# Causal attention pipelined by pairs of heads, a reordered head of the relative attention, and a 32-bit last down product

## Chip, cores and metric

The kernel runs as one program on all 8 cores of one Trainium2 chip. Cores 0 to 3 are one die, 4 to 7 the other. Each core does half the tokens of one of four batch items in the second layer; the first layer's attention is done on both cores of a pair, for all 512 tokens. Nothing is exchanged between cores. The metric is the device time of the slowest core, in microseconds.

## Reference

Two layers, each an attention and a mixture of experts, each behind a layer norm with a modulation (shift, gain, gate) made from a vector `c`:

```python
h = layernorm(x) * (1 + ca) + sa
x = x + ga * attention(h)
h = layernorm(x) * (1 + cb) + sb
x = x + gb * experts(h)
```

`x` is (4, 512, 128) in float32. The parts that the change touches:

```python
# layer 0 attention: 16 heads of 8, causal
q = (x @ Wq).reshape(b, t, h, d) * scale; k = (x @ Wk)... * scale; v = (x @ Wv)...
dot = where(causal, einsum('bqhd,bkhd->bhqk', q, k), -inf)
out = einsum('bhqk,bkhd->bqhd', softmax(dot), v) @ Wo
# layer 0 experts: 8 experts of 256, top 2, and a shared one
y = sum_e (silu(x @ w1[e].T) * (x @ w3[e].T)) @ w2[e].T * combine[:, e]
# layer 1 attention: relative positions, 16 heads of 8
content = einsum('bihd,bjhd->bhij', q + u_bias, k)
pos = relative_shift(einsum('bihd,jhd->bhij', q + v_bias, p))
out = einsum('bhij,bjhd->bihd', softmax((content + pos) * dh**-0.5), v) @ Wo + bo
```

Layer 1's experts (64 of width 64, top 8 in groups, and a shared one) are not touched.

## The kernel before

The stages follow one another in blocks: layer norm, causal attention, layer norm, first experts, two layer norms, relative attention, layer norm, second experts, store. Each block writes a program for each engine by hand; each engine works through its own in order, and they meet in semaphores. So the order of calls in a block is the order of each engine's queue. The hidden state lies with its 128 features on the partitions.

**Causal attention** (`add_causal_attention`). The 16 heads are 4 groups of 4. A group's queries and keys are projected (L298, L303), rounded on ScalarE (L440, L445) and stacked on VectorE (L497, L505), where the low halves of 32-bit numbers take rows of their own so that products at reduced precision keep the digits. GpSimd spreads the keys over padded tiles (`pad_keys`), and splits expert weights in the background. A head's scores are made twice: `scores` makes queries by keys, from which VectorE takes each query's maximum (L516, `maximum`, two heads at once, for one tile of 128 queries, so 256 to 1024 elements). The maxima are turned on TensorE (`turn_maxima`, L337), added to the stacked queries (`add_maxima`, L523), and `key_scores` (L350, L352) makes keys by queries less the maximum, from which ScalarE makes the exponentials (L453). `values` (L362) multiplies by the values and ones, `copy_out`, `sums` (L370) and `normalise` (L528, L531) end the group.

The period is a group. `body(p)` on TensorE: turn the maxima of group p; two score steps of group p+1; the values of group p-1 (tiles 0 and 1); then 12 key units of group p, with the other six score steps of group p+1, the rest of the values, the sums of group p-1 behind unit 4, and the projections of group p+2 behind units 3 and 6 between them. VectorE: add the maxima, then eight maxima with the stacks and `normalise` between. The first group's scores stand ahead, each followed by three idle products (`keep_clock`, L67), which compute nothing that is used.

**Relative attention** (`add_relative_attention`). The 16 heads run one by one with the next heads' preparation beside them. Per head: `frequencies` (L723, L725) on TensorE, `rotate` on VectorE (L966), sums and rounding on GpSimd (L1038 to L1042), `diagonal` (L740) and `join` (L975, L977), `scores` (L750 and the three products at L692 to L694), `maximum` (L982), the exponential (L882), turning (L775, L887) and `values`. Ahead of the loop stand the projections of groups 0 and 1, `project_values` (L700), and the first three frequency steps. `project_values` writes the bank of the second group's queries, so it waits for ScalarE to have read them, which waits for `sum_positions(1)` on VectorE.

**First experts** (`add_gated_moe`). 18 units of 128 hidden rows. Each has three products of reduced precision up, twice, a gate, and three down (`lower`, L1227 to L1230), on a rounded copy of the hidden rows (ScalarE, L1300) and the rest (VectorE, L1321). The last unit's chain ends the stage.

Of the kernel before, what the change touches and what calls it, by code (L numbers as in the profile page):

```python
# [22 lines left out]
P = 128  # L23
# [12 lines left out]
HG = 4  # L36
# [188 lines left out]
def add_causal_attention(nc, xT, hT, vall, wqk, wv, wo, gate, k, keys, raw_split, start, background):  # L225
# [9 lines left out]
    with ExitStack() as ctx:  # L235
# [14 lines left out]
        HALF = NST // 2  # L250
# [16 lines left out]
        NS = 2 * NB  # L267
# [3 lines left out]
        def bank_of(u):  # L271

            pair, n = divmod(u, 6)
            return 2 * pair + n % 2, n // 2
# [18 lines left out]
        def _(pe):  # L293
            def project_queries(g):
                if g >= 2:
                    pe.wait_ge(qmax_ready, g - 1)
                    pe.wait_ge(k_stacked, g)
# [13 lines left out]
            def scores(g, s):  # L311
                pair, i = divmod(s, NB)
                if s == 0:
# [5 lines left out]
                wait_past(pe, max_ready, g * NS + s - 1)  # L319
                w = max(i + 1, 2) * P  # L320
                tile = slice(i * P, (i + 1) * P)
                for n, bank in enumerate(score_banks(s)):
                    h = 2 * pair + n
# [9 lines left out]
            def turn_maxima(g):  # L333
                pe.wait_ge(max_ready, NS * (g + 1))
                pe.wait_ge(k_stacked, min(g + 2, NG))
                for i in range(NB):
                    tr = pe.transpose(TURNED[:, i * P:(i + 1) * P], negmax[:, i, :], k["ident"])  # L337
                tr.then_inc(max_turned, 1)

            def key_scores(g, u):  # L340
                if u == 0:
                    pe.wait_ge(qmax_ready, g + 1)
                    pe.wait_ge(k_padded, HG * (g + 1))
                if g == 0:
                    pe.wait_ge(k_stacked, 2)
                wait_past(pe, exp_ready, g * NST + u - 1)
                h, kind = bank_of(u)
                bank = exp_bank(g * NST + u)
                for j, c in PARTS[kind]:
                    pe.matmul(bank[:, c:c + T - j * P], keys[g * HG + h][:, j * P:(j + 1) * P], qmax[:, j * P:T], start=(c == 0), stop=False, skip_group_check=True)  # L350
# [4 lines left out]
            def values(g, j):  # L355
# [3 lines left out]
                pe.wait_ge(exp_ready, NST * g + HALF + 2 * (kind_of[j] + 1))  # L359
# [26 lines left out]
            def idle_products(p, count):  # L386
                if p == NG:
                    keep_clock(pe, k, ps[:, 0, :], count)

            def before():  # L390
# [5 lines left out]
                for s in range(NS):  # L396
                    scores(0, s)
                    keep_clock(pe, k, ps[:, 7, :], 3)

            def body(p):  # L400
                now, ahead, more, tail = p < NG, p + 1 < NG, p + 2 < NG, p > 0
# [5 lines left out]
                if tail:  # L407
                    values(p - 1, 0)
                    values(p - 1, 1)
                else:  # L410
                    project_values()
                for u in range(NST):
                    if now:
                        key_scores(p, u)
                    if tail:
                        if u == 1:
                            values(p - 1, 3)
                            values(p - 1, 2)
                        elif u == 4:
                            idle_products(p, 6)  # L420
                            sums(p - 1)
                            idle_products(p, 6)
                    if ahead and u in (2, 4, 5, 6, 7, 8):
                        scores(p + 1, (2, 4, 5, 6, 7, 8).index(u) + 2)
                    if more and u == 3:
                        project_queries(p + 2)
                    if more and u == 6:
                        project_keys(p + 2)
# [7 lines left out]
        def _(act):  # L436
# [10 lines left out]
            def exp(g, u):  # L447
                n = g * NST + u
# [1342 lines left out]
```

## Time and profile before

| | |
|---|---|
| runs before: median of 3 | 299.54 us (299.19 to 300.46) |
| profiled execution: its time | 297.48 us |
| span of its slowest core (core 0) | 295.7 us |
| spans of the other cores | 290.9 to 293.6 us |
| TensorE busy, share of the span | 264.0 us, 89% |
| VectorE, ScalarE, GpSimd busy | 176.4, 147.1, 128.9 us |
| causal attention, first projection to last output | 14.8 to 88.6 us |
| first experts | 97.3 to 144.9 us |
| relative attention, from its first product | 155.8 us on |

Times inside the profile count from the start of the span of the core named, core 0 where none is. A busy time is the sum of an engine's instructions; matmuls overlap each other, so a busy TensorE may be waiting in part. The granted clock is the share of TensorE's full 2.4 GHz that it was given in a stretch; 0.50 is the lower level of 1.2 GHz.

### The profile page before, as it was taken

To read this page: it belongs to the slowest core of one execution; us is meant where nothing else is said; L and a number is where in the kernel's file an instruction comes from. 1 tells how busy PE (TensorE), PEld (TensorE's weight loads), DVE (VectorE), ACT (ScalarE), POOL (GpSimd) and SP (SyncE) were. 2 spreads that over 40 slices of the span, in tenths; PEclk is the share of its full clock that TensorE was granted. 3 is DMA by queue.
4 is the path that set the end of the run, shared out by engine and by line. 5 is a ranking of instruction groups with operands and counts; after the bars stand their busy time and mean duration, and the time that the engine had idled before them with its cause. 6 is when DMAs were issued, how large, how long until landed. Compare 5 with 4: busy or idle time off the path is not lost. (4 is left out here: it accounts for less than half of the span.)

```text
span 295.7 us, 4952 instructions; the slowest of 8 cores (290.9 to 295.7 us)
## 1 busy us (share of the span) xinstructions
PE 264.0 (89%) x1730; PEld 200.4 (68%) x1730; DVE 176.4 (60%) x420; ACT 147.1 (50%) x274; POOL 128.9 (44%) x186
## 2 busy tenths in 40 slices
PE   1597989798998599999888699999999999889996
PEld 0444655565566488888565477788989895689794
DVE  1738573746026578999665364577868662461663
ACT  1630545534745354455454333774656653658910
POOL 9434978589702499300222383246867600010000
PEclk9999999999999979999999655999999999999999
DMA  6384223222000423000007000000000000000000
GB/s 144 118 197 127 73 71 94 89 73 71 18 2 0 144 71 89 1 2 1 19 17 297 7 1 0 0 3 2 0 3 1 2 0 2 0 2 0 0 3 18
DMA packets 5768, 13.03 MB, mean 44 GB/s; under 512 B 1776, under 2 KB 3184, under 8 KB 5616
## 3 DMA queue, kind: packets, MB, share of 16 engines
q1 hardware_dynamic: 5744, 12.72, 14.4%
q8 instruction: 14, 0.23, 0.3%
q14 instruction: 10, 0.08, 0.1%
HBM read 12.59 MB, written 0.13 MB: 43 GB/s over the span
## 5 line engine op out<-in xcount | busy, mean ns | idle before, releaser
L453 ACT ACTIVATE cau_pT<-cau_ps 128x512 f32<-128x512 f32 (+1 forms) x48 | 24.3, 528 | 29.5 <-PE cau_ps L352 29.2
L982 DVE CUSTOM_DVE_ANT_0 rel_ps<-rel_ps,rel_diag 128x512 f32<-128x512 f32 x32 | 22.3, 700 | 20.1 <-PE rel_ps L694 19.0
L516 DVE TENSOR_REDUCE cau_negmax<-cau_ps 128x2 f32<-128x256 f32 (+3 forms) x32 | 25.7, 822 | 12.7 <-PE cau_ps L330 12.5
L882 ACT ACTIVATE rel_probs<-rel_ps,rel_negmax 128x512 f32<-128x512 f32 x32 | 21.9, 689 | 18.5 <-DVE rel_negmax L982 18.1
L1235 PE MATMUL m_ps<-h_hi,up_hi 128*128 128x512 f32 (+1 forms) x70 | 24.7, 353 | 0.0
L887 ACT COPY rel_pT<-rel_ps 128x512 f32<-128x512 f32 x31 | 18.1, 583 | 13.1 <-PE rel_ps L775 13.1
L1236 PE MATMUL m_ps<-h_lo,up_hi 128*128 128x512 f32 (+1 forms) x70 | 24.0, 343 | 0.0
L1237 PE MATMUL m_ps<-h_hi,up_lo 128*128 128x512 f32 (+1 forms) x70 | 24.0, 343 | 0.0
L1587 POOL TENSOR_TENSOR up_lo<-raw,up_hi 128x512 fp32r<-128x512 f32 (+1 forms) x18 | 22.5, 1252 | 1.4
L775 PE MATMUL rel_ps<-const,rel_probs 128*128 128x128 f32 x128 | 20.1, 283 | 0.1
L740 PE MATMUL rel_ps<-pe,rel_g 128*128 128x132 f32 x128 | 19.0, 296 | 0.0
L1300 ACT CAST m_hid_hi<-m_hidden 128x512 fp32r<-128x512 f32 x18 | 11.2, 621 | 13.6 <-DVE m_hidden L1339 11.1
L740 PEld LDWEIGHTS rel_ps<-pe,rel_g 128*128 128x128 f32 x128 | 17.4, 208 | 0.3 <-issue 0.2
L1387 PE MATMUL m_ps<-m_hidden,down 128*128 128x256 f32 x64 | 16.7, 383 | 0.6 <-DVE m_hidden L1445 0.6
L775 PEld LDWEIGHTS rel_ps<-const,rel_probs 128*128 128x128 f32 x128 | 15.3, 145 | 2.2 <-issue 0.6
L1445 DVE TENSOR_TENSOR m_hidden<-m_ps,m_acts 128x512 f32<-128x512 f32 x16 | 11.0, 691 | 6.9 <-PE m_ps L1401 5.6
L1578 POOL CAST up_hi<-raw 128x512 fp32r<-128x512 f32 (+1 forms) x18 | 12.9, 716 | 5.0 <-DMA raw<-in_up 3.3
L1321 DVE TENSOR_TENSOR m_hid_lo<-m_hidden,m_hid_hi 128x512 fp32r<-128x512 f32 x18 | 13.7, 764 | 1.9 <-ACT m_hid_hi L1300 0.7
L1237 PEld LDWEIGHTS m_ps<-h_hi,up_lo 128*128 128x128 f32 x70 | 13.4, 192 | 1.6
L1236 PEld LDWEIGHTS m_ps<-h_lo,up_hi 128*128 128x128 f32 x70 | 13.5, 193 | 1.4
L1235 PEld LDWEIGHTS m_ps<-h_hi,up_hi 128*128 128x128 f32 x70 | 13.4, 192 | 1.4
L1310 ACT ACTIVATE m_acts<-m_ps 128x512 f32<-128x512 f32 x18 | 10.6, 596 | 7.2 <-PE m_ps L1237 7.1
(298 smaller groups left out, 691.3 us busy)
## 6 DMA issues: line engine op xcount, KB each, us to landing
raw<-in_up SPq DMA_DIRECT2D x8, 512.0 KB, 3.7
down<-in_down SPq DMA_DIRECT2D x1, 2176.0 KB, 9.2
wqk<-in_wqk SPq DMA_DIRECT2D x2, 512.0 KB, 6.2
raw<-in_down SPq DMA_DIRECT2D x2, 512.0 KB, 3.5
wmod<-in_wmod SPq DMA_DIRECT2D x2, 384.0 KB, 6.4
const_own<-in_own SPq DMA_DIRECT2D x1, 522.0 KB, 5.5
raw<-in_pe SPq DMA_DIRECT2D x1, 512.0 KB, 3.2
raw<-in_wp SPq DMA_DIRECT2D x1, 512.0 KB, 3.5
```

The lines of the kernel that those rows point to most:

```text
L453: act.activation(pT[:, (g * HG + h) % NPT, kind * T:kind * T + w], exp_bank(n)[:, 0:w], ACT.Exp).then_inc(exp_ready, 1)
L516: ve.tensor_reduce(negmax[:, i, col:col + QW + 1:QW], ps[:, first:first + 2, 0:(i + 1) * P], AX_X, ALU.max, negate=True).then_inc(max_read ...
L740: mm = pe.matmul(DIAG[:, i, m * REG:(m + 1) * REG], g32[n % 3][:, lo:lo + P], pe_32[:, m, keys], start=True, stop=True, skip_group_check=True)
L775: tr = pe.transpose(bank[:, jj * TQ + i * P:jj * TQ + (i + 1) * P], probs[:, n % 2, i, j * P:(j + 1) * P], k["ident"])
L882: act.activation(probs[:, n % 2, i, :], S(i), ACT.Exp, bias=negmax[:, n, i:i + 1], scale=-1.0).then_inc(exp_ready, 1)
L887: act.copy(pT[:, n % NPT, 2 * half:2 * half + 2, :].rearrange("p j q -> p (j q)"), TURN).then_inc(copied, 1)
L982: ve.tensor_tensor_reduce(S(i), S(i), diag_of(n, i), -1.0, -NEG, ALU.add, ALU.min, negmax[:, n, i:i + 1]).then_inc(max_ready, 1)
L1235: pe.matmul(out, w_hi, h_hi, start=True, stop=False, skip_group_check=True)
L1236: pe.matmul(out, w_hi, h_lo, start=False, stop=False, skip_group_check=True)
L1237: return pe.matmul(out, w_lo, h_hi, start=False, stop=True, skip_group_check=True)
L1387: mm = pe.matmul(OUT, down[:, u, :], rows, start=(u == 0), stop=(u == NU1 - 1), skip_group_check=True)
L1587: pool.tensor_tensor(parts[n][1][:, to], src, rounded.bitcast(F32), ALU.subtract).then_inc(raw_split, 1)
```

## The change

1. Causal attention: the period becomes a pair of heads (eight periods, `NP`), with 6 key units each. Four score steps of the next pair stand in a period. `qmax` and `negmax` get a second buffer. The maxima are turned and added for each pair. In odd periods 1 and 3 the next group's projections and stacks come in; in even periods the group before gets its values, sums and `normalise`, which stands behind the second maximum. Only four score steps, rather than eight, stand ahead of the first turn.
2. Relative attention: TensorE gets 6, 6 and 8 idle products in place of 4; `frequencies(2)` and `project_values` move behind the first head's scores; VectorE sums the second group's positions before the first join, and stacks its positions and queries and adds the value bias in the first head's turn.
3. First experts: the last unit's hidden rows are no longer split, and its down product is one 32-bit product with weights of its own (`down_last`), loaded by one more DMA.

```diff
@@ causal attention
-        qmax = sb("qmax", [P, T], F32R)
-        negmax = sb("negmax", [P, NB, P])
-        NST = 3 * HG
+        qmax = [sb(f"qmax{i}", [P, T], F32R) for i in range(2)]
+        negmax = [sb(f"negmax{i}", [P, NB, P]) for i in range(2)]
+        NP = 2 * NG
+        NST = 6
...
-            for p in range(NG + 1):
+            for p in range(NP + 1):
                 body(p)
@@ TensorE
-            def turn_maxima(g):
-                pe.wait_ge(max_ready, NS * (g + 1))
-                pe.wait_ge(k_stacked, min(g + 2, NG))
+            def turn_maxima(p):
+                pe.wait_ge(max_ready, NB * (p + 1))
+                pe.wait_ge(k_stacked, min(2 + p // 2, NG))
...
-                for s in range(NS):
-                    scores(0, s)
+                for i in range(NB):
+                    scores(0, i)
                     keep_clock(pe, k, ps[:, 7, :], 3)
...
+                now, ahead, tail = p < NP, p + 1 < NP, p > 0 and p % 2 == 0
+                done = p // 2 - 1
                 if now:
                     turn_maxima(p)
                 if ahead:
                     scores(p + 1, 0)
+                if tail:
+                    values(done, 0)
+                    values(done, 1)
+                elif p == 0:
+                    project_values()
+                if ahead:
                     scores(p + 1, 1)
...
                 for u in range(NST):
                     if now:
                         key_scores(p, u)
+                    if tail and u == 1:
+                        values(done, 3)
+                        values(done, 2)
+                    if tail and u == 4:
...
+                        sums(done)
...
+                    if ahead and u in (2, 4):
+                        scores(p + 1, 1 + u // 2)
+                    if p in (1, 3):
+                        if u == 3:
+                            project_queries(2 + p // 2)
+                        elif u == 5:
+                            project_keys(2 + p // 2)
@@ VectorE
...
+                for i in range(NB):
+                    if p + 1 < NP:
+                        maximum(p + 1, i)
+                    if p in (1, 3):
+                        if i == 1:
+                            stack_queries(2 + p // 2)
+                        elif i == 3:
+                            stack_keys(2 + p // 2)
+                    if i == 1 and p > 0 and p % 2 == 0:
+                        normalise(p // 2 - 1)
@@ relative attention, TensorE
-            keep_clock(pe, k, S(2), 4)
+            keep_clock(pe, k, S(2), 6)
             diagonal(0)
-            project_values()
+            pe.wait_ge(q_stacked, 1)
+            keep_clock(pe, k, S(0), 6)
             frequencies(1)
-            frequencies(2)
+            keep_clock(pe, k, S(0), 8)
...
+                if n == 0:
+                    frequencies(2)
+                    project_values()
@@ relative attention, VectorE
+            sum_positions(1)
             join(0)
-            sum_positions(1)
-            add_value_bias()
-            stack_positions(1)
             rotate(1)
-            stack_queries(1)
             for n in range(NH):
...
                 maximum(n, 0)
                 if n == 0:
+                    stack_positions(1)
+                maximum(n, 1)
+                if n == 0:
                     rotate(2)
-                maximum(n, 1)
+                    stack_queries(1)
+                    add_value_bias()
@@ first experts
+                if u == NU0 - 1:
+                    pe.wait_ge(hidden_ready, NU0)
+                    pe.matmul(OUT, down_last, hidden[:, u % 2, :], start=False, stop=True, skip_group_check=True).then_inc(down_done, 1)
+                    return
...
-            round_hidden(NU0 - 1)
...
-            split_hidden(NU0 - 1)
...
+            sp.dma_start(down0_last[:], a["down0"][:, (NU0 - 1) * D:]).then_inc(late_loaded, 16)
```

## Rows read from the trace of the kernel before

**Rows 1.** Stretches of the causal stage, core 0: length, busy us by engine, granted clock.

```profile
28.93:81.69 52.76, 47.89 (x364) 30.50 (x364) 26.20 (x41) 27.45 (x55) 42.38 (x52) 1.00 0.23 68
58.33:71.69 13.36, 12.48 (x104) 8.13 (x105) 7.74 (x12) 6.30 (x13) 11.88 (x18) 1.00 0.18 47
```

**Rows 2.** Timeline, VectorE, causal stage: start, duration, line, tiles, idle before.

```profile
23.84 1.55 DVE L516 TENSOR_REDUCE cau_negmax<-cau_ps 128x2 f32<-128x1024 f32 x2
...
35.52 0.75 DVE L497 SCALAR_TENSOR_TENSOR cau_qst<-cau_qhi,const,cau_ps 128x512 fp32r<-128x512 f32 x1 [0.99 <-ACT cau_qhi L440]
...
59.02 0.69 DVE L523 TENSOR_TENSOR cau_qmax<-cau_qst,cau_ps 128x512 fp32r<-128x512 f32 x1 [0.75 <-PE cau_ps L337]
...
66.13 0.35 DVE L531 TENSOR_TENSOR cau_onorm<-cau_ps,cau_recip 128x64 f32<-128x64 f32 x2
```

**Rows 3.** Timeline, TensorE, relative attention, core 0, same columns.

```profile
155.80 0.68 PE L706 MATMUL rel_ps<-hx,wqk 128*128 128x259 f32 x2 [0.30 <-PEq L134]
...
160.19 0.60 PE L67 MATMUL rel_ps<-idle 128*128 128x256 bf16 x4
160.62 1.09 PE L740 MATMUL rel_ps<-pe,rel_g 128*128 128x132 f32 x8
164.27 1.85 PE L700 MATMUL rel_ps<-wv,hx 128*128 128x128 f32 x8 [2.56 <-ACT rel_qhi L866]
...
168.01 0.76 PE L750 MATMUL rel_ps<-rel_kst,rel_qst 32*128 32x512 f32 x1
...
190.01 0.50 PE L750 MATMUL rel_ps<-rel_kst,rel_qst 32*128 32x512 f32 x1
```

**Rows 4.** A stretch of the relative attention, core 0; the granted clock reads 0.50.

```profile
176.00:180.00 4.00, 4.00 (x12) 2.74 (x12) 0.76 (x2) 2.25 (x5) 2.09 (x4) 0.50 0.00 0
```

**Rows 5.** Timeline, TensorE, relative attention, core 1.

```profile
157.67 0.68 PE L706 MATMUL rel_ps<-hx,wqk 128*128 128x259 f32 x2 [0.30 <-PEq L134]
...
177.12 0.50 PE L750 MATMUL rel_ps<-rel_kst,rel_qst 32*128 32x512 f32 x1
...
187.61 0.50 PE L750 MATMUL rel_ps<-rel_kst,rel_qst 32*128 32x512 f32 x1
```

**Rows 6.** Timeline, TensorE, causal stage, core 0.

```profile
31.07 0.48 PE L350 MATMUL cau_ps<-cau_qmax,up_hi 128*128 128x512 f32 x1
...
33.78 1.08 PE L298 MATMUL cau_ps<-h,wqk 128*128 128x512 f32 x2
...
34.85 0.71 PE L328 MATMUL cau_ps<-up_hi,cau_qst 128*128 128x512 f32 x2
...
65.14 0.66 PE L370 MATMUL cau_ps<-const,cau_o 128*128 128x128 f32 x4
```

**Rows 7.** Groups by shape, 14 to 88 us: count, busy us, mean ns, idle before.

```profile
L453 ACT ACTIVATE cau_pT<-cau_ps 128x512 f32<-128x512 f32 x32 | 18.8, 599 | 26.5 <-PE cau_ps L352 26.2
...
L516 DVE TENSOR_REDUCE cau_negmax<-cau_ps 128x2 f32<-128x1024 f32 x8 | 9.8, 1221 | 0.1
...
L516 DVE TENSOR_REDUCE cau_negmax<-cau_ps 128x2 f32<-128x768 f32 x8 | 7.7, 957 | 10.1 <-PE cau_ps L330 10.1
...
L505 DVE SCALAR_TENSOR_TENSOR cau_kst<-cau_khi,const,cau_ps 128x512 fp32r<-128x512 f32 x4 | 3.0, 745 | 2.6 <-ACT cau_khi L445 2.6
```

**Rows 8.** Timeline, GpSimd, head of the relative attention, core 0.

```profile
161.49 0.73 POOL L1042 TENSOR_TENSOR rel_glo<-rel_g,rel_ghi 128x258 fp32r<-128x258 f32 x1
```

**Rows 9.** Timeline, end of the first experts, core 0.

```profile
142.17 0.62 ACT L1300 CAST m_hid_hi<-m_hidden 128x512 fp32r<-128x512 f32 x1 [1.36 <-DVE m_hidden L1339]
...
143.56 0.50 PE L1230 MATMUL m_ps<-m_hid_lo,down_hi 128*128 128x512 f32 x1
```

**Rows 10.** View of all cores: span and mean granted clock of one core.

```profile
core 1: 293.3 us, clock 0.971
```

**Rows 11.** First experts, core 0: TensorE behind the router.

```profile
103.23 1.12 PE L1139 MATMUL m_ps<-const,r_stack 128*128 128x128 f32 x4 [2.06 <-DVE r_stack L1222]
```

**Rows 12.** The stretch behind the router, core 0; the granted clock reads 0.68.

```profile
104.00:108.00 4.00, 4.00 (x14) 3.25 (x13) 2.66 (x4) 2.42 (x6) 3.72 (x4) 0.68 0.41 122
```

More of the change, by code:

```diff
@@ L309, in project_values, with scores @@
                 mm.then_inc(v_done, 1)
-            def scores(g, s):
-                pair, i = divmod(s, NB)
-                if s == 0:
+            def scores(p, i):
+                g, s = group_of(p), NB * p + i
+                if i == 0:
                     pe.wait_ge(q_stacked, g + 1)
@@ L318, in scores @@
                         pe.wait_ge(k_padded, HG * (g + 1))
[L319 removed]
+                wait_past(pe, max_ready, s - 1)
                 w = max(i + 1, 2) * P
                 tile = slice(i * P, (i + 1) * P)
[L322 to L323 removed]
+                for h, bank in zip(heads_of(p), score_banks(s)):
                     if g == 0:
@@ L414, in body @@
                         key_scores(p, u)
[L415 to L428, printed above, removed]
+                    if tail and u == 1:
+                        values(done, 3)
+                        values(done, 2)
+                    if tail and u == 4:
+                        if p == NP:
+                            keep_clock(pe, k, ps[:, 0, :], 6)
+                        sums(done)
+                        if p == NP:
+                            keep_clock(pe, k, ps[:, 0, :], 6)
+                    if ahead and u in (2, 4):
[5 more added lines that the diff above has]
+                            project_keys(2 + p // 2)
             periods(before, body)
@@ L474, in body @@
             def body(p):
-                now, more, tail = p < NG, p + 2 < NG, p > 0
                 for u in range(NST):
-                    if now:
+                    if p < NP:
                         exp(p, u)
-                    if u == 2 and tail:
-                        copy_out(p - 1)
-                    if u == 3 and more:
-                        round_queries(p + 2)
-                    if u == 6 and more:
-                        round_keys(p + 2)
+                    if u == 2 and p > 0 and p % 2 == 0:
+                        copy_out(p // 2 - 1)
+                    if p in (1, 3):
+                        if u == 3:
+                            round_queries(2 + p // 2)
+                        elif u == 5:
+                            round_keys(2 + p // 2)
                     if u == 1 and p == 0:
@@ L542, in before @@
                 stack_keys(0)
-                for s in range(NS):
-                    maximum(0, s)
-                    if s == 2:
+                for i in range(NB):
+                    maximum(0, i)
+                    if i == 0:
                         stack_queries(1)
-                    if s == 4:
+                    if i == 2:
                         stack_keys(1)
             def body(p):
-                now, ahead, more, tail = p < NG, p + 1 < NG, p + 2 < NG, p > 0
-                if now:
+                if p < NP:
                     add_maxima(p)
-                for s in range(NS):
-                    if ahead:
-                        maximum(p + 1, s)
-                    if more and s == 2:
-                        stack_queries(p + 2)
-                    if more and s == 5:
-                        stack_keys(p + 2)
-                    if tail and s == 2:
-                        normalise(p - 1)
+                for i in range(NB):
+                    if p + 1 < NP:
+                        maximum(p + 1, i)
+                    if p in (1, 3):
+                        if i == 1:
[4 more added lines that the diff above has]
+                        normalise(p // 2 - 1)
             periods(before, body)
@@ L574, in pad_keys @@
                     pool.wait_ge(k_padded, g * HG + h + 1)
-            pool.memset(negmax[:], 0.0).then_inc(zeroed, 1)
+            for tile in negmax:
+                pool.memset(tile[:], 0.0).then_inc(zeroed, 1)
             tasks = background(pool)
-            pool.wait_ge(zeroed, 1)
+            pool.wait_ge(zeroed, 2)
             pad_keys(0)
@@ L1240, with add_gated_moe @@
 LAG = 3
-def add_gated_moe(nc, xP, h, h_hi, h_lo, gate_w, bias, gate, w_hi, w_lo, down_hi, down_lo, select, mod_next, k, start):
+def add_gated_moe(nc, xP, h, h_hi, h_lo, gate_w, bias, gate, w_hi, w_lo, down_hi, down_lo, down_last, select, mod_next, k, start):
     with ExitStack() as ctx:
```

86 lines of the change are left out of this document (40 added, 46 removed).

## Prediction

> **What bounds the kernel now.** I read the page's slices first, then all cores, then the three stages that the change touches as timelines of TensorE and of VectorE, and the first experts' end. The kernel is one chain of stages. TensorE looks busy nearly everywhere, so the question in each stage is which wait ends last.
>
> In the causal stage, from the first turn of the maxima at 28.93 to the last values at 81.69, four groups take 52.76 us and TensorE is busy for 47.89 of them at full clock, with small waits only [rows 1]. One group period runs from turn to turn, 58.33 to 71.69. Inside it, VectorE is a queue in program order: it adds the maxima, reduces, normalises the group before, and reduces again [rows 2]. With eight score steps to a period, the reductions behind a late normalise still have half a period of exponentials beside them.
>
> In the relative attention, TensorE stands for 2.56 us before the value product (164.27, waiting for the second group's queries on ScalarE) [rows 3]. After it the granted clock reads 0.50, the 1.2 GHz level [rows 4]. From the first product of the stage to the fourth head's scores, core 0 needs 190.01 - 155.80 = 34.2 us, core 1, where the clock came back earlier, 187.61 - 157.67 = 29.9 [rows 3, 5].
>
> **Causal attention, step by step.** Eight pair periods replace four group periods. The products, exponentials and reductions stay the same in number. Four more turns and four more additions come in, 0.69 us each [rows 2] plus the transposes. What changes most is what stands between a turn and the next turn. I count each pair period from the start of its turn.
>
> The additions end 1.4 us after a turn (59.02 + 0.69 - 58.33) [rows 1, 2], so the first key product stands at 1.45 or later. The last reduction of a pair, 1.22 us, must end before the next turn, and only one small key unit lies on TensorE behind its scores.
>
> - Even periods 2, 4, 6. Up to the sums TensorE's queue holds just what it holds today in the third group (turn, two score steps, all values, key units 0 to 4, the third score step). Today the sums start at 65.14 - 58.33 = 6.8 [rows 1, 6]. I take 6.6, as the first score step waits some 0.2 us for keys there. Normalising ends 1.34 us behind the sums' start (66.13 + 0.35 - 65.14) [rows 2, 6], so at 7.95. In the new order it stands in front of the third and fourth maximum: + 0.96 + 1.22 [rows 7] + 0.06 = 10.2. Queued behind the normalise wait: both maxima, and behind them the turn and all of TensorE.
> - Periods 1 and 3. Key unit 0 at 1.45. From key unit 0 to the query product takes 33.78 - 31.07 = 2.71 [rows 6], so it starts at 4.16. The stacked queries are done 35.52 + 0.75 - 33.78 = 2.49 later [rows 2, 6], at 6.65. The third and fourth maximum wait behind this stack on VectorE: 8.85. Then the keys' stack, 0.745 [rows 7], for which the turn also waits: 9.6. The key product itself (1.08 us) and ScalarE's rounding fit before 8.85.
> - Period 5 has neither. Key unit 0 to the fourth score step is 34.85 - 31.07 = 3.78 less one projection, about 3.0. So it starts at 4.45, is ready at 5.3, and 1.22 more gives 6.6.
> - Period 0. The first key unit stands at 31.07 - 28.93 = 2.14 as today [rows 1, 6]. The copy of the values sits before the third exponential and the fourth score step follows near 5.2. Ready 6.05, turn at 7.4.
> - Period 7 has no scores ahead. 1.45 plus six exponentials at 0.6 at most [rows 7] with their hand-over: 5.2.
>
> Sum: 7.4 + 9.6 + 10.2 + 9.6 + 10.2 + 6.6 + 10.2 + 5.2 = 69.0 us, against 52.76.
>
> The stage starts earlier, since only four score steps stand before the first turn. VectorE has done three maxima and one stack by 23.84 [rows 2]. The new order does the same four, then one stack and the longest maximum: 23.84 + 0.745 + 1.22 = 25.8. With the waits between them filled it is 25.3. I take 25.5, that is 3.4 earlier. Net for the stage: 69.0 - 52.8 - 3.4 = **+12.8 us**. Bounds: if half of each late wait is covered, +7; with nothing gained at the start, +16. The removed idle products cost nothing here. The cover they gave is gone, though, and TensorE now stands for about 1.8 us before the first turn.
>
> **Relative attention.** Six idle products instead of four end 0.2 us later (0.43 us for four) [rows 3], so the diagonal runs from 160.84 to about 161.8. Six idle products 0.65, one frequency step 0.45 and eight idle products 0.87 lead to 163.8. The first scores start there rather than at 168.01: the last operand they need, GpSimd's low part, ends at 161.49 + 0.73 = 162.2 today [rows 8]. The value product moves behind them and no longer stops TensorE. GpSimd's padding for head 4 now waits for the positions stacked behind the first maximum, near 166.5, and the second head's sums queue behind it. They are ready near 168.9 and needed near 170, so this costs nothing, and 1 us if the cover is gone. The first head step I put at 5.9 us, from VectorE's queue of two maxima, two rotations, three stacks, the bias and a join. The bounds are 5.2 and 7.7: half of core 1's next two heads, 187.61 - 177.12 = 10.5 [rows 5], and today's step at the low clock. Those next two at full clock take 10.5. So the fourth head's scores come 163.8 - 155.8 + 5.9 + 10.5 = 24.4 us after the stage's first product, against 34.2 on core 0 and 29.9 on core 1: **-9.8 us and -5.5 us**.
>
> **Last unit of the first experts.** Today: rounding at 142.17, the last of three products ends at 143.56 + 0.50 = 144.06 [rows 9]. A 32-bit product of this shape takes 1.08 us [rows 6] and can start at 142.2, when the rounding starts today: 143.3, so **-0.8 us** (bounds -0.5 and -1.0). The extra load stands on SP's queue in the causal stage. Ahead of it are the next weight loads, which wait for GpSimd's splitting anyway: nothing, and a few tenths on a background that no one in this stage waits for if that cover is gone.
>
> **The sum.** Core 1: 293.3 + 12.8 - 0.8 - 5.5 = 299.8 [rows 10]. Core 0, the profile's span: 295.7 + 12.8 - 0.8 - 9.8 = 297.9. The slowest core becomes one like core 1. The profiled execution took 297.48 for a span of 295.7, 1.8 more, so 301.5 to 301.6. The median of the runs is 2.1 above that profile. A core that starts the relative stage as late as core 1 and stays at the low clock as long as core 0 would end at 293.3 + 4.3 + 1.8 = 299.4, which is the median. That second half is what the change takes away, so I add no offset.
>
> I add one thing. TensorE will stand for about 2 us at six places in the causal stage. Today a stand of 2.06 us behind the router [rows 11] is followed by a stretch at 0.68 of the clock: 4 x 0.32 = 1.3 us of product time lost [rows 12]. It need not follow every time. I take one and a half of them on the slowest core, 2 us. Forecast **303.5 us**.
>
> The Trainium skill (TensorE: Matmul & The Clock Gate, section HAM oscillation — how this bites in real kernels) describes a kernel whose products per tile are shorter than the wait behind them, so that the clock is cut again in every tile. By that rule each of the six stands would cost its cut, which is the first rival; the trace agrees for one stand of that length [rows 11, 12] and has the full clock where the waits are shorter [rows 1].
>
> **The rivals.**
> - The clock in the causal stage falls at most boundaries. For it: the router's stand. Against it: the cut does not follow every stand of this length. Six cuts at 1.3 us instead of one and a half: 301.5 + 8 = 309.5. Chance 0.18.
> - The relative stage still falls to the low level although the hole is filled. Then only the earlier first scores count, 168.01 - 163.8 = 4.2, and the slowest core is like core 0: 295.7 + 12.8 - 0.8 - 4.2 + 1.8 + 2 = 307. Chance 0.12.
> - No measurable change: the late waits cost half (+7 to +9) and the clock gain comes in full. 301.5 - 4 = 298 to 301. Chance 0.10.
> - Faster: the reductions hide behind exponentials and TensorE remains the bound in the causal stage. The place is the wait of each turn; it decides if a pair period stays under 7 us on average. Then the stage holds the 47.9 us of products, 8 us of small waits and turns, from 25.5: 81.4, no loss. With the other two parts: 293.3 - 0.3 - 0.8 - 5.5 + 1.8 = 288.5. Against it: the program order on VectorE. Chance 0.08.
>
> **The chances.** Forecast 0.52, with its own range 300.5 to 307. Half a per cent (1.5 us) is about what a measurement of this kernel can tell from no change, so 298.0 to 301.0 counts as the same. Slower: 0.52 + 0.18 + 0.12 = 0.82. Same 0.10, faster 0.08. The range 299 to 310 holds the forecast, both slower rivals, and a part of the third.
>
> **What would show it.** Right: turns on TensorE 9.5 to 10.5 us apart for periods 1 to 4 and 6, each following a 1024-element reduction or a key stack; TensorE idle about 2 us before them; the first turn near 25.5 and the last values near 94.5; clock 1.00 through the head of the relative attention; its value product behind the first scores. Wrong: periods under 7 us, which would mean that the sums or the query stack come earlier than their queue lets me see; or long stretches at 0.50 in either attention.

## Result, and the profile after

The changed kernel takes 312.37 us (median of 4 runs, 309.83 to 335.74) against 299.37 us in the same comparison, a ratio of 1.0381 [1.0242, 1.0521]. In some runs the cores of one die are slower together, whatever the kernel; such runs, here 314.56 and 335.74, are left out of the ratio, and below out of every ratio, median and range. The other two stand at 309.83 and 310.18, so 310.0 is what other kernels are compared with. The direction was forecast; the median lies 8.9 us above the forecast of 303.5 and above the range, which ended at 310, and the 310.0 still lies 6.5 above the forecast, at the end of the range. The profiled execution took 310.18.

The view of all cores comes first:

```profile
core 0: 308.4 us, clock 0.934
core 1: 307.7 us, clock 0.933
...
core 5: 302.6 us, clock 0.966
...
core 7: 301.1 us, clock 0.966
```

Before the change core 1 had 293.3 us at 0.971 [rows 10]; here the best mean clock of any core is 0.966, and the cores with the lowest clock have the longest spans.

The turns of the maxima on TensorE's timeline, core 0 (start, duration, line, tiles, idle before it and who ended the wait):

```profile
25.38 1.11 PE L336 MATMUL cau_ps<-const,cau_negmax 128*128 128x128 f32 x4 [1.55 <-DVE cau_negmax L517]
36.95 1.11 PE L336 MATMUL cau_ps<-const,cau_negmax 128*128 128x128 f32 x4 [0.87 <-DVE cau_negmax L517]
48.19 0.63 PE L336 MATMUL cau_ps<-const,cau_negmax 128*128 128x128 f32 x4 [1.65 <-DVE cau_kst L506]
...
58.01 0.66 PE L336 MATMUL cau_ps<-const,cau_negmax 128*128 128x128 f32 x4 [1.90 <-DVE cau_negmax L517]
...
97.26 0.66 PE L336 MATMUL cau_ps<-const,cau_negmax 128*128 128x128 f32 x4 [1.90 <-DVE cau_negmax L517]
102.89 4.40 PE L363 MATMUL cau_ps<-cau_pT,vall 128*32 128x512 f32 x32
```

The first turn is where it was expected, and the waits are the expected ones: a maximum or a key stack on VectorE. What was not expected is in the durations. The first two turns take 1.11 us instead of 0.66, and the last values 4.40 us. The same stretches by window, core 0 (length, busy time by engine, granted clock, DMA share, GB/s):

```profile
25.38:36.95 11.57, 10.59 (x45) 7.17 (x45) 3.99 (x5) 3.52 (x7) 10.49 (x13) 0.50 0.30 80
36.95:48.19 11.24, 9.19 (x40) 6.02 (x41) 5.22 (x7) 4.33 (x8) 0.33 (x2) 0.77 0.10 39
48.19:58.01 9.82, 7.92 (x72) 4.88 (x73) 4.33 (x8) 3.32 (x7) 8.92 (x12) 1.00 0.09 28
58.01:69.91 11.90, 10.10 (x41) 6.05 (x41) 5.05 (x7) 4.33 (x8) 2.94 (x4) 0.71 0.28 90
...
97.26:107.22 9.96, 8.79 (x52) 4.32 (x53) 0.69 (x1) 3.05 (x6) 0.00 (x0) 0.66 0.01 2
```

Core 7, whose clock held at first, gives the first pair period at the upper level:

```profile
25.13:32.80 7.67, 6.20 (x45) 4.34 (x45) 3.90 (x5) 3.32 (x7) 7.04 (x9) 1.00 0.29 79
```

Core 0 needs 11.57 us for the same period, all of it at 0.50 (the 1.2 GHz level), though TensorE is busy for 10.59 of them. In the whole causal stage [rows 1] showed 1.00.

VectorE's timeline, core 0, around the turns at 48.19 and 58.01:

```profile
45.27 2.08 DVE L517 TENSOR_REDUCE cau_negmax<-cau_ps 128x2 f32<-128x768 f32 x2
47.30 0.75 DVE L506 SCALAR_TENSOR_TENSOR cau_kst<-cau_khi,const,cau_ps 128x512 fp32r<-128x512 f32 x1
48.86 0.69 DVE L525 TENSOR_TENSOR cau_qmax<-cau_qst,cau_ps 128x512 fp32r<-128x512 f32 x1 [0.81 <-PE cau_ps L336]
...
55.31 0.26 DVE L530 RECIPROCAL cau_recip<-cau_ps 128x16 f32<-128x16 f32 x1 [3.19 <-PE cau_ps L371]
55.60 0.35 DVE L533 TENSOR_TENSOR cau_onorm<-cau_ps,cau_recip 128x64 f32<-128x64 f32 x2
55.87 2.08 DVE L517 TENSOR_REDUCE cau_negmax<-cau_ps 128x2 f32<-128x768 f32 x2
```

These are the two queues of the prediction. In an odd period two maxima and the key stack stand in front of the turn; in an even one the normalise waits for the sums (idle 3.19 us), and both late maxima wait behind it.

The relative attention on TensorE, core 0, which answers to [rows 3]:

```profile
178.28 0.68 PE L709 MATMUL rel_ps<-hx,wqk 128*128 128x259 f32 x2 [0.30 <-PEq L134]
...
186.38 0.50 PE L753 MATMUL rel_ps<-rel_kst,rel_qst 32*128 32x512 f32 x1
...
189.15 1.16 PE L703 MATMUL rel_ps<-wv,hx 128*128 128x128 f32 x8
...
202.69 0.50 PE L753 MATMUL rel_ps<-rel_kst,rel_qst 32*128 32x512 f32 x1
```

The fourth head's scores start 202.69 - 178.28 = 24.4 us after the first product, and 24.4 us after it on each of the eight cores. The value product takes 1.16 us instead of 1.85, and TensorE no longer stands in front of it. From 178 to 203 the granted clock reads 1.00; it was 0.50 in [rows 4].

The end of the first experts, core 0, which answers to [rows 9]:

```profile
164.69 0.68 DVE L1350 TENSOR_TENSOR m_hidden<-m_ps,m_scaled 128x512 f32<-128x512 f32 x1
165.43 1.13 PE L1280 MATMUL m_ps<-m_hidden,down_last 128*128 128x512 f32 x2
```

From the hidden rows, ready at 165.37, to the end of the product at 166.56 is 1.2 us. Before, the rounding starts as the rows are ready, and the chain takes 144.06 - 142.17 = 1.9 us [rows 9].

**Where the time went, core 0.** Values end at 102.89 + 4.40 = 107.29 instead of 81.69 + 2.36 = 84.05: +23.2. Relative attention -9.8, last down product -0.7. Sum +12.7, and the span grew by 308.4 - 295.7 = 12.7.

### The profile page after: what moved, and what is told of

It reads as the page before. It is cut to its first block and busy times, and to the rows that moved or that the text cites. A ratio compares the mean times of both kernels' runs of the same rounds, so it can differ in the third digit from the quotient of the medians.

```text
span 308.4 us, 5006 instructions; the slowest of 8 cores (301.1 to 308.4 us)
## 1 busy us (share of the span) xinstructions
PE 274.9 (89%) x1749; PEld 206.6 (67%) x1749; DVE 177.3 (58%) x423; ACT 146.7 (48%) x273; POOL 129.0 (42%) x187
## 5 line engine op out<-in xcount | busy, mean ns | idle before, releaser
L889 ACT ACTIVATE rel_probs<-rel_ps,rel_negmax 128x512 f32<-128x512 f32 x32 | 21.9, 688 | 13.2 <-DVE rel_negmax L989 12.7
L778 PE MATMUL rel_ps<-const,rel_probs 128*128 128x128 f32 x128 | 19.2, 274 | 0.1
L336 PE MATMUL cau_ps<-const,cau_negmax 128*128 128x128 f32 x32 | 6.6, 340 | 12.5 <-DVE cau_negmax L517 9.2
L743 PE MATMUL rel_ps<-pe,rel_g 128*128 128x132 f32 x128 | 17.2, 276 | 0.0
L1312 ACT CAST m_hid_hi<-m_hidden 128x512 fp32r<-128x512 f32 x17 | 10.5, 620 | 11.9 <-DVE m_hidden L1350 11.8
L778 PEld LDWEIGHTS rel_ps<-const,rel_probs 128*128 128x128 f32 x128 | 14.6, 140 | 2.1 <-issue 0.6
L743 PEld LDWEIGHTS rel_ps<-pe,rel_g 128*128 128x128 f32 x128 | 15.6, 190 | 0.1
L351 PE MATMUL cau_ps<-cau_qmax,up_hi 128*128 128x512 f32 (+3 forms) x32 | 14.9, 529 | 0.2
```

Source lines behind the costliest of these rows:

```text
L743: mm = pe.matmul(DIAG[:, i, m * REG:(m + 1) * REG], g32[n % 3][:, lo:lo + P], pe_32[:, m, keys], start=True, stop=True, skip_group_check=True)
L778: tr = pe.transpose(bank[:, jj * TQ + i * P:jj * TQ + (i + 1) * P], probs[:, n % 2, i, j * P:(j + 1) * P], k["ident"])
L889: act.activation(probs[:, n % 2, i, :], S(i), ACT.Exp, bias=negmax[:, n, i:i + 1], scale=-1.0).then_inc(exp_ready, 1)
```

## Experiments

The kernel before was measured again beside each group of experiments and stood at 297.7, 297.6, 297.8 and 297.7 us. Ratios are to it.

**The parts, each for itself.** First the kernel before with nothing but the causal attention of the change:

```diff
 # the kernel before, with
-            for p in range(NG + 1):
+            for p in range(NP + 1):
...
-                pe.wait_ge(max_ready, NS * (g + 1))
+                pe.wait_ge(max_ready, NB * (p + 1))
```

> The kernel before with the causal attention by pairs alone. Clock theory (the late maxima make TensorE stand before each turn; the stands themselves cost about 11 us, and the low granted clock that follows them about as much again): the relative attention keeps its old hole, so the whole is the changed kernel plus 5.5 to 9.8 us plus 0.8 us, 319 to 323 us, a ratio to before of 1.065 to 1.08. Rival (the parts work on each other, for example an earlier or later relative stage changes the clock of the causal one): clearly outside 1.06 to 1.085.

Measured: 319.9 us (two runs, 319.44 and 320.33), 22.2 above the kernel before. Then the reverse, the kernel after with the old causal attention:

```diff
 # the kernel after, with
-            for p in range(NP + 1):
+            for p in range(NG + 1):
```

> The changed kernel with the causal attention by groups as before. Forecast of the relative part and the down product: fourth head's scores 24.4 us after the stage's first product on every core, end of the first experts 0.8 us earlier, so 6 to 11 us less than before on the slowest core: 289 to 293 us, ratio 0.97 to 0.98. Rival (the gain of the relative part needs the shifted start that the pairs bring): clock at 0.50 in its head again and a ratio above 0.985.

Measured: 289.69 us (288.92 to 293.02), ratio 0.9743 [0.9681, 0.9805]. The causal part alone loses, and the rest wins 8.0 us by the medians. 22.2 - 8.0 = 14.2, against 310.0 - 297.7 = 12.3 for the whole change. The parts add to within 2 us.

The last down product by itself, with weights of its own (the rounding and the splitting of the last hidden rows go, as in the change):

```diff
 # the kernel before, with
...
+                if u == NU0 - 1:
+                    pe.wait_ge(hidden_ready, NU0)
+                    pe.matmul(OUT, down_last, hidden[:, u % 2, :], start=False, stop=True, ...)
+                    return
...
```

> The kernel before with the 32-bit last down product alone. Forecast: end of the first experts 0.8 us earlier on a core at full clock, no other difference, ratio 0.995 to 1.0, which the runs may not tell from no change. Rival (a 32-bit product is slower than the chain it replaces): the last product ends later than 1.9 us after the last hidden rows are ready.

Measured: 297.45 us (296.77 to 297.83, 10 runs), ratio 0.9993 [0.9969, 1.0017]. The time can't tell it from nothing. The trace can: on core 0 from hidden rows ready (142.64 + 0.68) to the product's end (143.38 + 1.13) is 1.2 us, as above, so 0.7 us less.

**The clock in the causal stage.** The stands in front of the turns are filled with idle products; no other wait changes:

```diff
 # the kernel after, with
+        FILL = (8, 14, 16, 14, 16, 8, 16)
...
-                    keep_clock(pe, k, ps[:, 7, :], 3)
+                    keep_clock(pe, k, ps[:, 7, :], 3 if i < NB - 1 else 15)
...
+                if now and ahead:
+                    keep_clock(pe, k, ps[:, 6 if p in (1, 3) else 7, :], FILL[p])
```

> The changed kernel with idle products in each stand of TensorE ahead of a turn (15 ahead of the first, 8 to 16 ahead of the others), sized to be shorter than the stand. Clock theory: granted clock 1.00 all through the causal stage, turns 7.7, 9.4, 9.8, 9.4, 9.8, 6.5, 9.8 us apart, whole 298 to 301 us, ratio 0.995 to 1.005. Rival (the low clock of the causal stage has another cause than the stands, such as the load of all cores or of the weight loading): clock stays low in places, 308 us or more; the idle products then only cost time.

Measured: 301.29 us (301.14 to 301.69, 3 runs), ratio 1.0114 [1.0082, 1.0147]: 8.7 us less than the changed kernel, with the same distances from turn to turn as the full clock gives. The causal stage of core 0, up to the last turn and behind it:

```profile
20.00:88.64 68.64, 65.18 (x512) 43.01 (x510) 35.30 (x55) 25.96 (x52) 47.05 (x60) 1.00 0.25 72
88.64:100.00 11.36, 10.20 (x64) 5.42 (x65) 0.69 (x1) 3.64 (x7) 0.00 (x0) 0.70 0.01 1
```

Up to 88.64 the window reads 1.00 on all eight cores. So the clock is the second loss, and it is large. The time stands 0.3 us above the range that I had expected. Behind the last turn there is a stand that I had left unfilled:

```profile
90.07 0.49 PE L352 MATMUL cau_ps<-cau_qmax,up_lo 128*128 128x512 f32 x1 [0.78 <-DVE cau_qmax L528]
```

The clock falls there on this core and on core 2, and on none of the other six, which have the same stand. These two end at 299.3 and 299.1 us, the others at 294.6 to 297.4. The filler did not delay the first turn: TensorE still waits 0.22 us in front of it, and it lies between 25.1 and 26.6 on the eight cores with filler as without.

With about half as many idle products, some 0.6 to 1.0 us of each stand stays:

```diff
 # the filled kernel, with
-        FILL = (8, 14, 16, 14, 16, 8, 16)
+        FILL = (4, 7, 8, 7, 8, 4, 8)
...
-                    keep_clock(pe, k, ps[:, 7, :], 3 if i < NB - 1 else 15)
+                    keep_clock(pe, k, ps[:, 7, :], 3 if i < NB - 1 else 9)
```

> The kernel after with about half as many idle products in the causal stands as in the filled kernel: 9 before the first turn and 4, 7, 8, 7, 8, 4, 8 before the next seven, so about 0.8 to 1.1 us of each stand stay. Theory A (any stand near 1 us can call the cut): the clock falls on several cores in the causal stage, the slowest core loses 3 to 8 us against the filled kernel, 304 to 310 us. Theory B (only the long stands call it): the clock stays at 1.00 as in the filled kernel, turns at the same distances, 300 to 302.5 us. The relative attention with a stand of 0.79 us left speaks for A.

Measured: 301.36 us (301.25 to 301.54), ratio 1.012 [1.0102, 1.0138]: the second theory. Core 0, with two turns and the window over the first seven:

```profile
52.26 0.66 PE L337 MATMUL cau_ps<-const,cau_negmax 128*128 128x128 f32 x4 [1.03 <-DVE cau_negmax L520]
...
87.83 0.66 PE L337 MATMUL cau_ps<-const,cau_negmax 128*128 128x128 f32 x4 [1.03 <-DVE cau_negmax L520]
89.27 0.50 PE L352 MATMUL cau_ps<-cau_qmax,up_lo 128*128 128x512 f32 x1 [0.78 <-DVE cau_qmax L528]
```

```profile
20.00:88.00 68.00, 58.83 (x459) 37.95 (x459) 35.24 (x54) 25.36 (x51) 46.78 (x60) 1.00 0.24 70
88.00:100.00 12.00, 10.83 (x71) 6.07 (x71) 1.30 (x4) 3.63 (x7) 0.00 (x0) 0.72 0.00 0
```

On the eight cores the clock fell after none of the 56 stands ahead of the first seven turns (0.61 to 1.03 us). It fell after the eighth on six cores of eight, where 1.02 to 1.03 us, a turn, and 0.78 us follow one another. So the half that stays costs nothing ahead of these seven turns, but a stand under 1 us is not safe everywhere: the 0.78 us alone was followed by a fall on two cores of the filled kernel.

**The chain on VectorE.** The normalise moves behind the fourth maximum, the query stack behind the third; nothing is filled:

```diff
 # the kernel after, with
-                        if i == 1:
+                        if i == 2:
                             stack_queries(2 + p // 2)
...
-                    if i == 1 and p > 0 and p % 2 == 0:
+                    if i == 3 and p > 0 and p % 2 == 0:
                         normalise(p // 2 - 1)
```

> The changed kernel with VectorE's queue reordered: normalise behind the fourth maximum, and the query stack behind the third. Queue theory: the turns of even periods no longer wait for the sums, 8.9 us in place of 9.8, odd ones with stacks 8.7 in place of 9.4, 4 us less on the chain; with shorter stands fewer clock cuts on top, 303 to 308 us, ratio 1.01 to 1.03. Rival (scores, not VectorE's queue, set the turn): no period shorter by more than 0.2 us at full clock.

Measured: 306.1 us (two runs, 306.01 and 306.24), ratio 1.0274 [1.0232, 1.0315]. Core 0, turns on TensorE and the last steps of VectorE ahead of them:

```profile
48.13 0.63 PE L336 MATMUL cau_ps<-const,cau_negmax 128*128 128x128 f32 x4 [1.65 <-DVE cau_kst L506]
57.13 0.66 PE L336 MATMUL cau_ps<-const,cau_negmax 128*128 128x128 f32 x4 [1.08 <-DVE cau_negmax L517]
```

```profile
47.24 0.75 DVE L506 SCALAR_TENSOR_TENSOR cau_kst<-cau_khi,const,cau_ps 128x512 fp32r<-128x512 f32 x1 [0.80 <-ACT cau_khi L446]
...
55.84 1.23 DVE L517 TENSOR_REDUCE cau_negmax<-cau_ps 128x2 f32<-128x1024 f32 x1 [0.93 <-PE cau_ps L329]
```

An even period is 57.13 - 48.13 = 9.00 us instead of 9.82, and its stand 1.08 instead of 1.90. The odd ones stay at 9.42, where I had said 8.7. That is 2.5 us less on the chain, where I had said 4. The order on VectorE did set the even periods. With it mended, VectorE itself waits in front of the last link: 0.93 us for the fourth score step from TensorE, and in odd periods 0.80 us for the rounded keys from ScalarE. So what is left of a period is a chain over three engines, and no run here shortens that.

Both together, late normalise and filled stands:

```diff
 # the filled kernel, with the two edits of the one just above
```

> Both repairs of the causal attention by pairs: normalise behind the fourth maximum, the query stack behind the third, and the stands filled (for the longer stands, so the idle products may push a turn by some tenths). Queue and clock theory: 301.5 less 2.5 to 4 us: 297.5 to 299 us, ratio 0.995 to 1.005, still no faster than the groups. Rival (the idle products now set the turn): 300 us or more.

Measured: 300.17 us (298.74 to 301.43), ratio 1.01 [1.0045, 1.0156]. Here the rival came in. Core 0, an even period:

```profile
43.80 0.63 PE L337 MATMUL cau_ps<-const,cau_negmax 128*128 128x128 f32 x4
...
51.56 1.91 PE L67 MATMUL cau_ps<-idle 128*128 128x256 bf16 x16
53.30 0.60 PE L337 MATMUL cau_ps<-const,cau_negmax 128*128 128x128 f32 x4
```

The even periods take 9.50 us, no stand is seen ahead of their turns, and the 16 idle products, counted for a stand of 1.9, now set the turn. Filler has to be counted again after each edit that shortens the wait it fills.

So they were counted again, with 7 more behind the last turn, and the relative head in its leaner form (below):

```diff
 # the kernel just above, with
-        FILL = (8, 14, 16, 14, 16, 8, 16)
+        FILL = (8, 14, 9, 14, 9, 8, 9)
...
-                    keep_clock(pe, k, ps[:, 7, :], 3 if i < NB - 1 else 15)
+                    keep_clock(pe, k, ps[:, 7, :], 3 if i < NB - 1 else 13)
...
+                if p == NP - 1:
+                    keep_clock(pe, k, ps[:, 0, :], 7)
```

> The pipeline by pairs at its best: normalise behind the fourth maximum, stacked queries behind the third, stands filled with counts fitted to each (13 before the first turn; 8, 14, 9, 14, 9, 8, 9; 7 behind the last turn), and the relative head with the new order alone. Theory (the chain on VectorE sets the pairs, and the clock is only a second loss on top): even periods 9.0 instead of 9.8 us, odd ones 9.4, first turn near 25.5, clock 1.00 on all cores up to the last values; causal stage about 8 us longer than by groups, so 293 to 297 us, still 7 to 10 us above the same kernel with groups (286.4). Rival (with the clock held, pairs match groups): 286 to 290 us.

Measured: 294.37 us (293.71 to 295.15, 3 runs), ratio 0.9885 [0.9859, 0.9911]. Core 0:

```profile
20.00:92.00 72.00, 67.89 (x544) 44.28 (x544) 36.52 (x55) 28.25 (x57) 46.81 (x60) 1.00 0.24 70
```

All eight cores read 1.00 there. The last values start at 90.8 us in the mean of the eight cores, against 82.8 in the same kernel with groups (286.38, next): 8.0 us later, and the time is 8.0 us above it too. With the clock held through the causal stage, pairs still lose what the chain of each period costs.

**The relative attention: order or filler.** First the order alone, without the 16 additional idle products and the wait that went with them, on top of the kernel with the old causal attention:

```diff
 # the kernel after with the old causal attention, with
-            keep_clock(pe, k, S(2), 6)
+            keep_clock(pe, k, S(2), 4)
             diagonal(0)
-            pe.wait_ge(q_stacked, 1)
-            keep_clock(pe, k, S(0), 6)
             frequencies(1)
-            keep_clock(pe, k, S(0), 8)
```

> Groups as before in the causal attention, the relative attention in the new order but with the old 4 idle products, the 32-bit last down product. Order theory (moving the value product removes the stand itself, the 6, 6 and 8 idle products only pass time): granted clock 1.00 in the head, first scores about 1.3 us earlier than with the idle products, whole 288 to 291 us, ratio 0.965 to 0.98. Fill theory (the idle products hold the clock): clock at 0.50 for 10 to 20 us in the head, ratio 0.985 to 1.0.

Measured: 286.38 us (286.32 to 286.52), ratio 0.9639 [0.96, 0.9678]. Core 0:

```profile
156.35 0.68 PE L706 MATMUL rel_ps<-hx,wqk 128*128 128x259 f32 x2 [0.30 <-PEq L134]
...
162.20 0.50 PE L750 MATMUL rel_ps<-rel_kst,rel_qst 32*128 32x512 f32 x1
```

First scores 5.85 us after the first product instead of 8.10, the fourth head's after 22.4 instead of 24.4. The order does all of the work, and the filler only delays it: from 155 to 185 us the clock reads 1.00 on all eight cores without it. Without it the kernel gains 2.0 us by the trace and 3.3 by the medians.

Then the filler alone, with nothing moved:

```diff
 # the kernel before, with
             diagonal(0)
+            pe.wait_ge(q_stacked, 1)
+            keep_clock(pe, k, S(0), 20)
             project_values()
+            keep_clock(pe, k, S(0), 8)
             frequencies(1)
```

> The kernel before, with 28 idle products around the value product in the head of the relative attention and nothing moved. Clock theory: granted clock 1.00 in the head, the first scores still near 11.5 us after the stage's first product, the fourth head's at about 27.5, so 2.4 to 6.6 us less than before: 291.5 to 295.5 us, ratio 0.978 to 0.992. Rival (the order is all that counts): no gain, ratio 0.995 or more.

Measured: 297.09 us (295.84 to 297.73, 8 runs), ratio 0.9993 [0.9972, 1.0015], where I had expected a gain. The big stand is gone (0.38 us left), and still core 0 falls:

```profile
169.03 0.38 PE L723 MATMUL rel_ps<-rel_ast,wpst 32*128 32x258 f32 x1 [0.79 <-DVE rel_rot L969]
```

```profile
172.00:184.00 12.00, 12.00 (x42) 9.62 (x42) 5.91 (x13) 4.63 (x9) 7.85 (x15) 0.50 0.00 0
```

Cores 1, 2 and 6 have the same stands and keep 1.00 in this head, the other five fall. Cores 1 and 6 end at 289.0, core 4 at 295.9. The slowest core sets the time, so nothing is gained. That the 0.79 us called the fall on core 0 is argued, not shown, as several short stands lie close together there.

**What is left: a fall behind the layer norm.** In the order-alone kernel seven of eight cores still read 0.69 to 0.86 from 96 to 107 us (the last expectation below says six; core 1 alone kept 1.00). I first put idle products ahead of the router's turn:

```diff
 # the order-alone kernel, with
                 if u == NSH - 1:
+                    keep_clock(pe, k, C(0), 16)
                     router.turn(pe)
```

> The kernel after with the old causal attention, the new order of the relative head without its extra idle products, the 32-bit down product, and 16 idle products ahead of the router's turn in the first experts. On its predecessor, the kernel with the new relative order alone, core 0 has the granted clock at 0.68 from 96 to 104 us and at 0.58 from 104 to 106 behind the router's stand, some 3 us of products lost; core 1 kept 1.00 and ended 1.8 us earlier. Theory (the stand calls the cut, the idle products fill it): every core keeps 1.00 there, 283 to 285.5 us against 286.4, ratio to the kernel before 0.95 to 0.961, all spans near 282.7. Rival (the router's turn is late for another reason, or the idle products delay it): no core gains and the turn comes up to 1.8 us later, 286 to 288 us.

Measured: 287.67 us (287.24 to 287.93, 4 runs), ratio 0.9657 [0.9642, 0.9673]: the rival. On six cores the clock has fallen before that, behind another stand, across the border from the layer norm to the experts (core 0):

```profile
98.45 1.77 PE L1127 MATMUL m_ps<-gate,h0f 128*128 128x8 f32 x8 [1.78 <-PEq L134]
...
100.00:102.00 2.00, 2.00 (x7) 1.61 (x7) 1.13 (x6) 1.19 (x2) 0.00 (x0) 0.50 0.75 195
```

TensorE has nothing to do there until GpSimd ends the low part of the norm. In the order-alone kernel it was the same on six cores. Only core 5 fell behind the router's own stand, of 1.87 us, so my first theory held for one core, and elsewhere the 16 idle products only delayed the router's turn. Twelve more idle products at the end of the norm's own block:

```diff
 # the order-alone kernel, with
-                              next_act=ACT.Exp, idle_products=(12, 14, 2, 8), ...
+                              next_act=ACT.Exp, idle_products=(12, 14, 2, 20), ...
```

> The kernel with the new relative order alone and 12 more idle products at the end of the layer norm in front of the first experts (20 instead of 8). There TensorE ends at 96.8 us and stands 1.78 us for GpSimd's low part, which ends at 98.2 and closes the block; the idle products fill 1.3 us of that and delay nothing. Before it, six of eight cores read 0.69 to 0.86 of the clock from 96 to 107 us and ended 0.3 to 1.8 us behind the cores that kept 1.00. Theory (this stand calls the cut, the one further on at the router's turn does not): all cores keep 1.00, spans 282.5 to 283.2, time 284.3 to 285.5 against 286.4, ratio to the kernel before 0.953 to 0.962. Rival (the cut there comes from something else, such as the router's eight small products): the clock still falls on most cores, 286 to 287 us, ratio 0.962 to 0.967.

Measured: 285.45 us (284.91 to 285.94), ratio 0.9597 [0.9583, 0.9611]. Core 0:

```profile
98.31 1.03 PE L1127 MATMUL m_ps<-gate,h0f 128*128 128x8 f32 x8 [0.49 <-PEq L134]
```

```profile
96.00:107.00 11.00, 9.66 (x56) 7.70 (x55) 7.36 (x29) 5.77 (x11) 4.41 (x6) 1.00 0.34 97
```

The window reads 1.00 on all eight cores. This version, old causal attention by groups, new relative order without added filler, 32-bit last product and filled norm, is 4% faster than the kernel before and, by the two ratios (0.9597 / 1.0381), 7.6% faster than the changed one.

## Why the prediction was right and where it failed

**Causal chain: right, a little long.** Periods where the clock was whole, against those forecast:

| period | 0 | 1, 3 | 2, 4 | 5 | 6 | 7 | sum |
|---|---|---|---|---|---|---|---|
| forecast | 7.4 | 9.6 | 10.2 | 6.6 | 10.2 | 5.2 | 69.0 |
| measured | 7.67 | 9.42 | 9.82 | 6.48 | 9.85 | 4.88 | 67.4 |

(Period 7 from cores of the filled kernel whose clock held, the others from the changed kernel.) The even ones were taken 0.4 us too long. The first turn, forecast at 25.5, is at 25.38. Without the clock the stage would have cost 67.4 + 25.4 - 81.7 = 11.1 us, not 12.8.

**Relative attention: right.** First scores 8.1 us after the first product (forecast 8.0), first head step 5.8 (5.9), the next two 10.5 (10.5), together 24.4 (24.4). The rival of a clock that still falls there did not come. The 8.0 holds the length of the idle products, which the forecast took as given; the order-alone kernel shows that 2.0 us of them were not needed.

**Last down product: right**, 0.7 against 0.8 us.

**The clock in the causal stage: the step that failed.** "I take one and a half of them on the slowest core, 2 us." The stands are the ones forecast; their count and price are not. Over the eight cores, the six stands of 1.5 to 1.9 us were followed by a fall in 26 of 48 cases: four times on cores 0, 1 and 2, two or three times on the others. Against 67.4 us for the eight periods and 2.36 for the last values, core 0 took 77.5 and 4.40: 12.2 us lost. The eight cores lose 5.2 to 12.2, together 71, which is 2.7 us a fall instead of 1.3. Put in place of the 2 us: 295.7 + 11.1 - 0.7 - 9.8 + 12.2 = 308.5, where core 0 shows 308.4.

The price was read too narrowly. [rows 12] is one window of 4 us on one core, and it opens after the fall has begun: the turn of [rows 11] already takes 1.12 us. Two windows of the kernel before, core 0 from that turn on, and core 1 from its stand of 1.79 us in front of the experts on:

```profile
103.00:107.00 4.00, 3.77 (x12) 3.21 (x13) 2.44 (x5) 2.31 (x5) 3.64 (x5) 0.57 0.20 36
...
98.00:109.00 11.00, 10.51 (x38) 8.74 (x39) 6.28 (x27) 5.61 (x10) 4.95 (x6) 0.69 0.30 97
```

The first is 4 x 0.43 = 1.7 us, and the second 11 x 0.31 = 3.4 us. Both stood in the trace when I took 1.3. And the count of one and a half had no row behind it at all, only that "the cut does not follow every stand". The rival of a fall at most boundaries was the nearest to the truth: four of six on the slowest core. That its 309.5 lies so near the 310.0 is luck. It added 8 us of cuts where 12.2 were lost, to a base of 301.5 taken from core 1, where core 0's own terms as measured give 295.7 + 11.1 - 0.7 - 9.8 + 1.8 = 298.1. The two errors offset each other.

The Trainium skill (TensorE: Matmul & The Clock Gate, section HAM oscillation — how this bites in real kernels), which stood beside that rival, describes a cut that comes again in each tile of a kernel whose products per tile are shorter than the wait behind them. That is not the case here: the period from 48.19 to 58.01 has TensorE busy for 7.92 us with a stand of 1.90, so its rule was no ground for a cut at each of the six stands, as the prediction took it. The traces agree in part: the fall does come again, but behind 26 stands of 48, and behind the 1.65 us in front of the third turn on none of the eight cores.

**The other rivals.** No change and faster both wanted the late waits covered or shorter; the chain excludes both even with the clock held (294.37 against 286.38 by groups).

## What to carry to other kernels

Where a new order makes TensorE stand in front of a step as long as here (1.5 to 1.9 us), price the clock from the longest low stretch that any core shows behind such a stand, and let the slowest core have one behind most of them. Look first for what in the queue makes it stand, then fill what is left, counting the idle products against the stand as measured: too many delay the turn (9.50 us for 9.00 above), and where no stand is they cost their own length. Finer pipelining shortens the first step and lengthens all others if each step holds a fixed chain of work, first in one engine's queue, then across engines.

## What the runs showed of the hardware beyond this

- The clock stays low long after the stand. Behind the first turn it read 0.50 for a whole period of 11.57 us with TensorE busy for 10.59 of them.
- The same stand at the same place is followed by a fall on some cores and not on others: behind the first turn (1.54 us) seven cores fell and core 7 did not; in front of the experts (1.78 us) it was six of eight in the order-alone kernel and three of eight in the kernel before.
- Stands of 0.6 to 1.0 us ahead of seven turns called none in 56 cases. Two close together (1.03 and 0.78 us) were followed by a fall on six cores of eight, and the 0.78 us with filler in front of the turn still on two of eight. What tells these cases apart no run here shows.
- Idle products of 128x256 in bf16 are as good as real ones for the clock: 1.00 from 20 to 92 us on all eight cores in the retuned kernel.
